# A graph network on one core: edge loads on two queues, edge tables made beside the first gathers, a last group normed by two engines

### What is the reference?

```python
edge_index = jnp.stack([src, dst])
x = _layernorm(x + _L0_gnn_ref(x, src, dst, ...))          # segment_sum(x[dst], src), two products
x = _layernorm(x + _L1_gnn_ref(x, edge_index, ...))        # two normalised graph convolutions
x = _layernorm(x + _L2_gnn_ref(x, src, dst, edge_weight, ...))  # two weighted hops, one product
x = _layernorm(x + _L3_gnn_ref(x, edge_index, ...))
# _L3 (gat):
    xt = jnp.matmul(x, weight).reshape(-1, heads, out_ch)
    alpha = softmax(leaky_relu(alpha_l[row] + alpha_r[col], 0.01), axis=1)
    tmp = jnp.einsum('nh,nhd->nd', alpha[:n], xt[col[:n]])
    out = broadcast_to(tmp[:, None, :], (n, heads, out_ch)).reshape(n, heads * out_ch)
```

### What was edited?

The edge loads go out from two queues: `key` from SyncE, `other` from ScalarE. The load of `weight` moves into the first edge phase, on SyncE, and its memset to the end of VectorE's part of `constants`. The reload of the ordered words and the making of the tables move out of the sort's block into the block of the first edge phase, where GpSimd waits only for `src_other`. 32 groups instead of 28 are counted in the edge phase, 17 instead of 21 beside the sort. In gat's last group ScalarE norms tiles 0 to 3 and VectorE tiles 4 to 7, and each half is stored for itself.

```diff
 def constants(nc, c, runs, tables, edges):
...
-            e.memset(edges["other"][:, 0:T], 0).then_inc(padded, 1)
-            e.memset(edges["weight"][:, :], 0.0).then_inc(padded, 1)
+            e.memset(edges["other"][:, 0:T], 0).then_inc(other_padded, 1)
...
             e.tensor_copy(c.identh[:, :], c.ident[:, :])
+            e.memset(edges["weight"][:, :], 0.0)
 
         @block.sync
         def _(e):
-            cut = (P - 1) * T
-            e.wait_ge(padded, 3)
-            for src, dst in ((edges["key_dram"], edges["key"]), (edges["other_dram"], edges["other"]),
-                             (edges["weight_dram"], edges["weight"])):
...
-            e.wait_ge(loaded, 16 * 9)
+            e.wait_ge(key_padded, 1)
+            load_edges(e, s, edges["key"], edges["key_dram"], loaded)
+            e.wait_ge(zeroed, 1)
+            e.dma_start(runs[s.NP:s.NP + P, :], c.zero_rows[:, :]).then_inc(zero_put, 16)
+            e.wait_ge(loaded, 16 * 3)
             e.wait_ge(zero_put, 16)
+
+        @block.scalar
+        def _(e):
+            e.wait_ge(other_padded, 1)
+            load_edges(e, s, edges["other"], edges["other_dram"], other_loaded)
+            e.wait_ge(other_loaded, 16 * 3)
+
+def load_edges(e, s, dst, src, loaded):
+    T, cut = s.T, (P - 1) * s.T
+    body = src[0:cut].rearrange("(p t) -> p t", t=T)
+    e.dma_start(dst[0:112, 0:T], body[0:112, :]).then_inc(loaded, 16)
+    e.dma_start(dst[112:127, 0:T], body[112:127, :]).then_inc(loaded, 16)
+    e.dma_start(dst[127:128, 0:s.last], src[cut:s.N].rearrange("(a t) -> a t", a=1)).then_inc(loaded, 16)
...
 class SourceSort:
...
-        self.counted_beside = self.s.full // R * R + R
+        self.counted_beside = self.s.full // R * R + 2 * R
...
+    def tables_sync(self, e):
+        e.wait_ge(self.stored, 16)
+        e.dma_start(self.ordered[:, :], self.sorted_dram[0:self.s.NP].rearrange("(p t) -> p t", t=self.s.T)
+                    ).then_inc(self.loaded, 16)
+
+    def tables_tensor(self, e, row_ps):
+        e.wait_ge(self.keys, 1)
+        e.transpose(row_ps[:, 0:P], self.first_key[:, 0:1].broadcast_to([P, P]), self.c.ident[:, :]).then_inc(self.row, 1)
+
+    def tables_vector(self, e, row_ps):
...
+        e.wait_ge(self.loaded, 16)
+        e.tensor_copy(tabs["other"][:, 0:T], parts[:, :, 0]).then_inc(self.others, 1)
+        then(e.tensor_copy(code[:, :], parts[:, :, 1]))
...
 (sort: the same steps taken out of its vector, sync and tensor parts; the sync part ends with the store)
...
 def edge_phase(...):
             @block.gpsimd
             def _(e):
+                if counts:
+                    e.wait_ge(counts.others, 1)
...
             @block.vector
             def _(e):
+                if counts:
+                    counts.tables_vector(e, carry_ps)
...
-                    run_groups(e, s, body, 1 if counts else 0)
+                    run_groups(e, s, body, 2 if counts else 0)
...
             @block.sync
             def _(e):
+                if counts:
+                    counts.tables_sync(e)
                 if beside:
                     beside.split_sync(e, split_sems, *beside_of)
+                    load_edges(e, s, counts.edges["weight"], counts.edges["weight_dram"], weights_in)
...
 def gat_phase(...):
             @block.sync
...
-                for k in (4, 3, 2, 1):
+                for k in (4, 3, 2):
                     store(NG - k, (NG - k) % R, False)
-                for b in range(R):
-                    e.wait_ge(put[b], 48 * uses(s, b))
+                b = (NG - 1) % R
+                for done, count, lo, hi in ((normed_too, G - SHARED, SHARED, G), (normed, (NG - 1) * G + SHARED, 0, SHARED)):
+                    e.wait_ge(done, count)
+                    part = slice((NG - 1) * G + lo, (NG - 1) * G + hi)
+                    e.dma_start(out_top[0:112, part, :], O[b][0:112, lo:hi, :]).then_inc(put[b], 16)
+                    e.dma_start(out_top[112:127, part, :], O[b][112:127, lo:hi, :]).then_inc(put[b], 16)
+                    e.dma_start(spill_view[:, part, :], O[b][127:128, lo:hi, :]).then_inc(put[b], 16)
...
             @block.scalar
...
-                    norm(*back(NG, NG % R, t, NORM))
+                    lg, lb, lt = back(NG, NG % R, t, NORM)
+                    if lg < NG - 1 or lt < SHARED:
+                        norm(lg, lb, lt)
...
             @block.vector
...
                 finish(NG - 1, (NG - 1) % R)
+                e.wait_ge(factors, NG)
+                b = (NG - 1) % R
+                for t in range(SHARED, G):
+                    e.tensor_scalar(O[b][:, t, :], O[b][:, t, :], scale[b][:, t:t + 1], shift[b][:, t:t + 1],
+                                    ALU.mult, ALU.add).then_inc(normed_too, 1)
```

More of the change, by code:

```diff
@@ L192, in constants @@
         zero_put = sem("zero_put")
-        padded, link = sem("padded"), sem("const_link")
-        loaded = sem("edges_loaded")
+        key_padded, other_padded, link = sem("key_padded"), sem("other_padded"), sem("const_link")
+        loaded, other_loaded = sem("key_loaded"), sem("other_loaded")
         block = ctx.enter_context(nc.Block(no_gpsimd_drain=True))
@@ L198, in _ @@
         def _(e):
-            e.iota(edges["key"][:, 0:T], pattern=[[1, T]], base=0, channel_multiplier=T).then_inc(padded, 1)
+            e.iota(edges["key"][:, 0:T], pattern=[[1, T]], base=0, channel_multiplier=T).then_inc(key_padded, 1)
             e.iota(num[:, :], pattern=[[1, s.T]], base=0, channel_multiplier=s.T)
@@ L249, in _ @@
             e.tensor_copy(c.identh[:, :], c.ident[:, :])
+            e.memset(edges["weight"][:, :], 0.0)
         @block.sync
         def _(e):
-            cut = (P - 1) * T
-            e.wait_ge(padded, 3)
-            for src, dst in ((edges["key_dram"], edges["key"]), (edges["other_dram"], edges["other"]),
-                             (edges["weight_dram"], edges["weight"])):
[L257 to L264, removed]
-            e.wait_ge(loaded, 16 * 9)
-            e.wait_ge(zero_put, 16)
+            e.wait_ge(key_padded, 1)
[3 more added lines that the diff above has]
+            e.wait_ge(loaded, 16 * 3)
+            e.wait_ge(zero_put, 16)
+        @block.scalar
[9 more added lines that the diff above has]
+    e.dma_start(dst[127:128, 0:s.last], src[cut:s.N].rearrange("(a t) -> a t", a=1)).then_inc(loaded, 16)
 class Network:
@@ L478, in __init__ @@
         self.link = sem("ends_link")
-        self.counted_beside = self.s.full // R * R + R
+        self.word, self.ordered = sb("word", [P, W], F32), sb("ordered", [P, T], F32)
+        self.code, self.eq = sb("code", [P, T], F32), sb("eq", [P, T], F32)
+        self.first_key, self.last_key, self.length = (sb("first_key", [P, 1], F32), sb("last_key", [P, 1], F32),
+                                                      sb("length", [P, 1], F32))
+        self.stored, self.loaded, self.others, self.table_link, self.keys, self.row = (
+            sem("stored"), sem("loaded"), sem("others"), sem("table_link"), sem("keys"), sem("row"))
+        self.counted_beside = self.s.full // R * R + 2 * R
         self.part = self.s.NG - self.counted_beside
@@ L542, in bases, with then @@
                  ).then_inc(self.based, 1)
+    def tables_sync(self, e):
[6 more added lines that the diff above has]
+    def tables_vector(self, e, row_ps):
+        c, tabs, T, code, eq, length = self.c, self.tabs, self.s.T, self.code, self.eq, self.length
+        first_key, last_key = self.first_key, self.last_key
+        n = [0]
+        def then(*made):
+            for ins in made:
+                ins.then_inc(self.table_link, 1)
+                n[0] += 1
+            e.wait_ge(self.table_link, n[0])
+        parts = self.ordered[:, :].bitcast(U16).rearrange("p (t two) -> p t two", two=2)
+        e.wait_ge(self.loaded, 16)
+        e.tensor_copy(tabs["other"][:, 0:T], parts[:, :, 0]).then_inc(self.others, 1)
+        then(e.tensor_copy(code[:, :], parts[:, :, 1]))
+        then(e.tensor_copy(first_key[:, :], code[:, 0:1]), e.tensor_copy(last_key[:, :], code[:, T - 1:T]))
+        e.sem_inc(self.keys, 1)
+        then(e.memset(tabs["same"][:, 0:1], 0.0),
+             e.tensor_tensor(out=tabs["same"][:, 1:T], in0=code[:, 1:T], in1=code[:, 0:T - 1], op=ALU.is_equal),
+             e.tensor_scalar(eq[:, :], code[:, :], first_key[:, 0:1], None, ALU.is_equal))
+        then(e.tensor_reduce(out=length[:, :], in_=eq[:, :], axis=AX.X, op=ALU.add))
+        then(e.tensor_scalar(length[:, :], length[:, :], -1.0, None, ALU.add))
+        e.wait_ge(self.row, 1)
+        then(e.tensor_tensor(out=tabs["fix_row"][:, :], in0=length[:, :], in1=c.node_f[:, 0:1], op=ALU.add),
+             e.scalar_tensor_tensor(out=tabs["fix"][:, :], in0=row_ps[:, 0:P], scalar=last_key[:, 0:1],
+                                    in1=c.lower[:, :], op0=ALU.is_equal, op1=ALU.mult))
     def sort(self):
@@ L554, in sort @@
```

(25 more changed lines are left out.)

### What does the profiler show before the change?

The page is one execution under the profiler, slowest core; times in us unless marked ns, Lnnn a source line. Parts: engine busy times, 40 slices in busy tenths (PEclk is TensorE's granted clock), DMA queues, the critical chain, the costliest instruction groups (busy, mean ns, idle before and its releaser), DMA issues. The chain is left out here.

```text
span 5842.3 us, 89575 instructions
## 1 busy us (share of the span) xinstructions
PE 3761.9 (64%) x17737; PEld 2751.1 (47%) x17737; DVE 4067.3 (70%) x11811; ACT 3278.0 (56%) x8584; POOL 4191.5 (72%) x4331
## 2 busy tenths in 40 slices
PE   5664499910018882001888799989989985666665
PEld 1110277710017771001666577767777774444443
DVE  9777699967752235776999766656666665766776
ACT  9793377732335553322666665556656664556555
POOL 0777677767777777777777677777767767777775
PEclk9655699955559996555999999999999997888777
DMA  0666799956668885666899799888879984545544
GB/s 5 201 210 201 209 305 308 309 192 206 203 221 306 310 307 202 202 203 240 327 347 343 280 320 317 317 300 321 317 266 318 320 307 144 161 154 156 165 155 134
DMA packets 390342, 1432.76 MB, mean 245 GB/s; under 512 B 100488, under 2 KB 157364, under 8 KB 284708
## 3 DMA queue, kind: packets, MB, share of 16 engines
q1 hardware_dynamic: 181844, 884.55, 41.9%
q0 software_dynamic: 201424, 496.26, 28.0%
q10 hardware_dynamic: 6912, 50.33, 2.1%
HBM read 881.97 MB, written 569.72 MB: 248 GB/s over the span
## 5 line engine op out<-in xcount | busy, mean ns | idle before, releaser
L142 POOL DMA_INDIRECT gcn_e_rows<-z,dst_other x784 | 765.5, 976 | 272.5 <-issue 223.5
L1334 PE MATMUL hop_e_out_ps<-w_hop,hop_e_hT 128*128 128x260 f32 x3136 | 835.0, 389 | 0.0
L1639 PE MATMUL gcn_n_out_ps<-w_gcn,gcn_n_hT 128*128 128x256 f32 x3136 | 812.3, 382 | 0.0
L1134 ACT ACTIVATE gcn_e_run<-gcn_e_run_ps 128x256 f32<-128x256 f32 x784 | 300.9, 384 | 721.1 <-DVE gcn_e_run_ps L1107 691.2
L1201 PE MATMUL gcn_e_carry<-gcn_e_run,dst_fix 128*128 128x256 f32 x4 | 2.4, 715 | 1028.5 <-ACT gcn_e_run L1134 1028.5
L142 POOL DMA_INDIRECT gin_e_rows<-in_x,src_other x392 | 385.3, 983 | 270.7 <-POOLq L563 151.5
L1334 PEld LDWEIGHTS hop_e_out_ps<-w_hop,hop_e_hT 128*128 128x128 f32 x3136 | 540.6, 192 | 65.2 <-ACT hop_e_hT L1366 8.8
L1107 DVE SCALAR_TENSOR_TENSOR gcn_e_run_ps<-gcn_e_run_ps,gcn_e_flag,gcn_e_rows 128x256 f32<-128x256 f32 x784 | 386.3, 493 | 259.0 <-DMA gcn_e_rows<-z,dst_other 222.6
L1639 PEld LDWEIGHTS gcn_n_out_ps<-w_gcn,gcn_n_hT 128*128 128x128 f32 x3136 | 538.6, 192 | 41.6
L2088 PE MATMUL gat_out_ps<-w_gat,gat_hT 128*128 128x260 f32 x1568 | 537.1, 477 | 1.0 <-ACT gat_XT L2116 0.9
L1702 ACT ACTIVATE gcn_n_hT<-gcn_n_hT_ps 128x256 f32<-128x256 f32 x784 | 301.1, 384 | 377.6 <-PE gcn_n_hT_ps L1626 366.9
(11 more groups left out here) (376 smaller groups left out, 11025.4 us busy)
## 6 DMA issues: line engine op xcount, KB each, us to landing
gcn_n_X<-z SPq DMA_DIRECT2D x98, 1024.0 KB
runs<-gcn_e_run SPq DMA_DIRECT2D x96, 1024.0 KB, 4.3
hop_e_first_made<-hop SPq DMA_DIRECT2D x49, 1040.0 KB
hop_n_X<-x SPq DMA_DIRECT2D x49, 1040.0 KB, 8.0
gcn_n_Y<-z SPq DMA_DIRECT2D x49, 1024.0 KB
gat_X<-x SPq DMA_DIRECT2D x49, 1024.0 KB
x<-gcn_n_O SPq DMA_DIRECT2D x48, 1040.0 KB
hop<-hop_e_made SPq DMA_DIRECT2D x48, 1040.0 KB
```

Of the source, the lines that this page charges most:

```text
L142: return e.indirect_dma_start(out=out, out_offset=None, in_=table, in_offset=bass.IndirectOffsetOnAxis(ap=index, axis=0))
L1134: e.activation(run[b][:, t, :], run_ps[t % RUNS][:, 0:D], ACT.Copy).then_inc(copied, 1)
L1334: last = e.matmul(out_ps[o][:, 0:WIDE], hT[t % RINGS][:, k, :], weight[:, k, :], start=(k == 0), stop=(k == KC - 1))
L1639: last = e.matmul(dst, hT[o][:, k, :], weight[:, k, :], start=(k == 0 and bias is None), stop=(k == KC - 1))
```

### How long did it take before?

| | |
|---|---|
| time, median of 3 (lowest to highest) | 5835.44 us (5833.72 to 5838.34) |
| profiled execution: its own time, span | 5844.0 us, 5842.3 us |
| busy: PE, PEld, DVE, ACT, POOL | 64%, 47%, 70%, 56%, 72% of the span |
| granted TensorE clock, mean | 0.823 |
| gathers of the first edge phase (L142, `gin_e_rows`) | 392, 983 ns each |
| traffic | 1432.76 MB, mean 245 GB/s |

### Did it help?

The edit hardly moved the run time (-0.19%).

| | before | after |
|---|---|---|
| time, median of 9 runs each | 5834.47 us (5828.45 to 5839.99) | 5821.85 us (5819.81 to 5829.22) |
| span of the profiled execution | 5842.3 us | 5821.4 us |
| first gather of the first edge phase | 155.36 us | 149.68 us |
| last gather of the kernel, and from there to the end | 5804.6 us, 37.7 us | 5784.5 us, 36.9 us |

The ratio is 0.9981, 95% interval 0.9973 to 0.9990: some 11 us faster, between 5.8 and 15.8.

The account below looks back on a forecast made before the run. It took GpSimd's steady gathers to set the end of the first edge phase, so serial stretches count in full: 2.4 (start) + 4.0 (sort's end) + 1.3 (gat's end) = 7.7 us off, giving 5827.7 us, range 5821 to 5834.

Parts of the forecast that it names:

- three places: Start of the sort, end of the sort and end of gat: 2.4, 4.0 and 1.3 us off, 7.7 us together.
- the first gather's 4.0 us: End of the sort: first gather needs only the first table's copy, so about 151.4 us instead of 155.36, 4.0 us off.
- counting four more groups beside the gathers: First edge phase: ScalarE has 4.8 us of 40 free for the counting; no gain or loss expected.
- The start, 2.4 forecast: Before the sort: loads on two queues and zero rows issued some 0.5 us earlier take 2.4 us off the path.
- the landing of the zero rows: Before the sort: zero rows, no longer waiting for the weight memset, land near 5.7 us.
- The gathers' pace: First edge phase: GpSimd issues gathers steadily every 1.25 us, so an earlier first gather moves the phase's end equally.
- The largest lead: First edge phase: gathers run at most 22 tiles ahead of VectorE's sums, where 28 are allowed.
- The slower outcome: First edge phase: ScalarE falls behind with counting, 26 us on the path, 5854 us; slower by over 0.2%: chance 0.05.
- The tail, 1.3 forecast: End of gat: four tiles normed on each engine and the last store's bytes halved take 1.3 us off.
- the issue of the last stores: End of gat: first three stores go out from about 5833.5 us, the last ends its issue near 5837.2.

Follow-up runs that it names:

- second series: The changed kernel timed once more with no edit, against the kernel before: 5822.76 us, ratio 0.9984.
- the second execution: The profiled execution of an unedited repeat: kernel before 5833.13 us, ratio 0.9999 against itself; changed kernel 5822.76 us, ratio 0.9984 against the kernel before.

### Why was the prediction right in its sum and not in every step?

**The outcome.** The forecast was a gain of 7.7 us, to 5827.7 us, from an earlier start of the sort, an earlier first gather and a shorter tail. The medians are 5821.85 against 5834.47 us, ratio 0.9981 (0.9973 to 0.9990), and in a second series on one chip 0.9984 (0.9975 to 0.9993). Direction and the three places hold. The main cause is that GpSimd, whose gathers are at a steady pace through the first edge phase, gets its first one at 149.7 us instead of 155.4. Of these 5.7 us, 3.7 come from the end of the sort and 1.95 from the start.

**The step that failed: the first gather's 4.0 us were credited to the move of the tables alone.** The prediction read the path to the first gather as VectorE's table work and a block's end, and expected nothing from counting four more groups beside the gathers. Beside the gathers that was right. At the other end it missed that the sort's block also waits for the counting of its 21 groups: ScalarE's part ends at 153.05 us and TensorE's last product on it at 153.6, so the block can't end before that, whatever VectorE does. With the tables moved alone the first gather came at 156.99 us, 1.7 us later than in the kernel before, because the reload of the ordered words (2.4 us from issue to use) then follows the counting; the kernel took 5833.0 us against 5835.3, ratio 1.0002 (0.9992 to 1.0012). With the four groups moved alone it came at 155.36, unchanged, ratio 0.9998 (0.9988 to 1.0008). With both it came at 151.54, and the kernel took 5827.8 against 5833.95 us, ratio 0.9989 (0.9980 to 0.9999). Taking the four groups back out of the whole change moved the first gather from 149.60 to 154.74, and the median from 5822.8 to 5826.9 us. The size came out right, 3.7 for 4.0 us, only because the change happened to have both parts; by its own reading the prediction would have given the same 4.0 us to the tables alone.

The Trainium skill, "DMA: Bandwidth & Descriptors", section "Anatomy of one DMA", puts a transfer issued by GpSimd at about 2.0 us plus its bytes over 436 GB/s. For the 200,704 bytes of the reload that is 2.5 us, an estimate from that page; the traces have 2.3 to 2.5 us from issue to use for this one from SyncE's queue, so it fits there too. It is this nearly fixed price that the change hides or exposes.

**The start, 2.4 forecast, 1.95 measured.** The prediction put the landing of the zero rows near 5.7 us and let the sort begin there (8.15 - 2.4 = 5.75). They landed at 5.5, 2.9 us after their issue, but the sort's first instruction came at 6.20, 0.66 us behind the landing. What the sum left out is this step from one block to the next; at the sort's end, in the kernel before, it was 0.46 us (VectorE, 154.21 to 154.67). VectorE's memset of the weights, moved to its end, ends at 5.51, so the trace doesn't tell whether it or the zero rows held the block. The second queue and the missing load of the weights were not run apart.

**The gathers' pace and the counting beside them.** Right: 32 gathers in 40 us both while the four extra groups are counted (ScalarE busy 35.3 of 40 us) and before. No wait of GpSimd for VectorE in that phase was over 0.3 us, which is its gap between any two gathers. The largest lead over VectorE's sums was estimated at no more than 22 tiles against an allowed 28. It is 23 in the profiled execution: when VectorE started its 25th sum, at 211.11 us, 47 gathers had started and 24 sums were done. The slower outcome, 26 us of counting on the path, did not appear.

**The tail, 1.3 forecast, 1.9 measured.** From the start of the last norm to the end it is 1.9 us less (10.1 to 8.2). The term that was too small is the issue of the last stores. It was to end 0.9 us earlier and ended 1.8 us earlier (4.1 us after the start of the norm instead of 5.9), as the last store, of half the tiles, took 0.25 us to issue and not 1.04. Of the 1.9 us only 1.2 arrived: from the last gather to the end there are 37.8 us before and 36.6 after, on one chip. What lies between is the last products of gat. In the kernel before (the second execution), the wait for the last gathered rows, and the stretch that begins 3.6 us behind the last gather:

```profile
5795.66 0.44 PE L2099 MATMUL gat_hT_ps<-ident,gat_A 128*128 128x128 f32 x2 [2.80 <-DMA gat_L<-scores,edge_src]
5795.00:5800.00 5.00, 4.34 (x14) 3.48 (x15) 4.93 (x7) 2.50 (x7) 0.00 (x0) 0.66 0.00 0
```

and the same in the changed kernel (the second execution):

```profile
5787.83 0.69 PE L2147 MATMUL gat_hT_ps<-ident,gat_A 128*128 128x128 f32 x2 [4.22 <-DMA gat_L<-scores,edge_src]
5787.30:5792.30 5.00, 4.47 (x13) 3.60 (x14) 4.93 (x7) 2.30 (x6) 0.00 (x0) 0.50 0.01 2
```

At a granted clock of 0.50, the 1.2 GHz level, instead of 0.66, the last products and all behind them come about 0.8 us later (the last norm starts 28.4 us after the last gather instead of 27.7). The new tail isn't needed for that: with only the tables moved, gat left as it was, the end also came 38.9 us after the last gather and not 37.8, at 0.50. The eight profiled executions are of two kinds. In four this stretch was at 0.50; in these TensorE had been at full clock (1.00) over the 5 us up to the last gather, and then waited 4.2 to 4.4 us for the last gathered rows. In the other four it was at 0.66; there TensorE had been at 0.72 to 0.83, so was later with the tiles before, and waited 2.8 to 3.2 us. The Trainium skill, "TensorE: Matmul & The Clock Gate", section "What's actually happening", calls the throttled state the default, released by activity. The trace agrees so far as the lower clock follows the longer wait. Why an execution is of one kind or the other is not settled; the three with the new tail were all of the slower kind, so a share of the change in this can't be excluded.

**The size of the whole.** The three places give 7.6 us, and the ratios 11 us (5.8 to 15.8) and 9 us (4.1 to 14.6). Both intervals hold 7.6, and nothing in the traces names a further gain of the change. That 7.6 lies so near the forecast 7.7 is partly luck: the start and the first gather came 0.45 and 0.3 us short, the tail 0.6 long. The measured median, 5821.85 us, is at the low edge of the forecast range of 5821 to 5834. With only the tables and the four groups moved the kernel took 5.1 us more than with the whole change (5827.8 against 5822.8), for which the traces give 1.95 + 1.9 = 3.9 us of start and tail; neither of these two was run alone. On the way the gain is not even steady. In the first node phase TensorE is busy for 94 to 99% at full clock, so this phase does not follow the gathers closely. The view of one tile, kernel before, second execution:

```profile
L142 POOL DMA_INDIRECT gin_n_A<-runs,src_end x392: 942/946/1205, 674.7 to 1174.3; - x196
L142 POOL DMA_INDIRECT gcn_e_rows<-z,dst_other x784: 942/946/1233, 1198.9 to 2724.8; - x196
```

and the changed kernel, second execution:

```profile
L142 POOL DMA_INDIRECT gin_n_A<-runs,src_end x392: 942/946/1245, 668.3 to 1169.5; - x196
L142 POOL DMA_INDIRECT gcn_e_rows<-z,dst_other x784: 942/946/1221, 1197.2 to 2720.8; - x196
```

6.4 us ahead when the node phase begins, it is 1.7 ahead when the next edge phase begins, and 7.7 at the last gather. Over eight executions of six kernels the node phase took 524 to 530 us. That scatter of the phases hides what the change does beyond its three places, and 3 us of the measured difference stay unexplained.

### What carries over to other kernels?

Before work is moved out of a block, list what every engine does until that block's end. Two chains of work that finish within 0.6 us of each other (VectorE's tables at 154.2 and the counting at 153.6 here) hold it in turn, and moving either alone gains nothing or costs a little. Where a stage runs at the steady pace of one engine, the start of that engine's first instruction is the number to follow, and one profiled execution gives it to 0.1 us where eleven timed runs leave an interval of 10 us. And before two traces are subtracted, compare an instruction that neither kernel changed: 3 ns on each of 4,312 gathers was more than all that the change does.

### What did the runs show of the hardware?

- A gather issued by GpSimd had a median of 949 ns in one profiled execution and 946 in seven others (the small ones of the last phase 947 and 944), with the granted clock of TensorE at 0.823 against 0.824 to 0.826 and the mean of VectorE's sums in the second edge phase at 493 ns in both. It followed the execution or the chip and not the kernel, and was worth 13 us of 5,840.
- The 128 KB of zero rows took 1.7 us from issue to landing behind three loads of one queue, and 2.9 us with a second queue's loads in flight.
- From the last instruction of a block (VectorE's, ending at 154.21 us in the kernel before) it was 0.42 us to ScalarE's first of the next block, 0.46 to VectorE's and 1.15 to GpSimd's first gather. A gather that waited only for one copy on VectorE in its own block started 0.28 us after it.
